# Layer-norm statistics of the second stage: VectorE's statistics instruction in place of sums and squares

### What does this kernel compute?

```python
z = layer_norm(_ln_c(x), ln_pair_g, ln_pair_b)
A = sigmoid(z @ gate1_w + gate1_b) * (z @ linear1_w + linear1_b) * m
B = sigmoid(z @ gate2_w + gate2_b) * (z @ linear2_w + linear2_b) * m
G = sigmoid(z @ gate_w + gate_b)
vals = einsum('bikc,bjkc->bijc', A, B)
x2 = x + G * (layer_norm(vals, ln_out_g, ln_out_b) @ out_w + out_b) * m
t = _ln_t(x2)                                             # over the 64 channels of each token
Wx = batch_norm(t @ W.T)                                  # mean and variance over all tokens
y_t = sigmoid(Wx_t + y_(t-1) @ V.T)                       # scan over 1024 steps
out = x2 + y
```

### Which lines change?

Both layer norms of the second stage get mean and variance from `bn_stats`. One instruction reads two groups of 64 channels, element by element in turn (channel 0 of both, channel 1 of both, and so on), so that what it returns for its even and for its odd elements are the mean and the sum of squared deviations of either group. Eight instructions of 128 elements serve one block. The half sums, the means made from them, ScalarE's squares and the sums of squares go; GpSimd subtracts the mean where it added its negative, and waits for its own centred block before it scales. VectorE's order in a step is rearranged.

```diff
         a_rows = wide[:, 4096:6144].rearrange("p (g f i) -> p g f i", g=2, f=CG)
         a_in_rows = sem("a_in_rows")
         vals = big[:].rearrange("p (s j c) -> p s j c", s=2, c=C)
-        v_sums, v_neg, x_sums, x_neg = (small[:, 2 * n:2 * n + 2, :] for n in range(4))
-        sums2_vx = small[:, 8:10, :]
+        stats_vx = small[:, 0:12, :].rearrange("p a b -> p (a b)")
+        stats = stats_vx.rearrange("p (s a r f) -> p s a r f", s=2, a=2, f=6)
+        moments = stats_vx.rearrange("p (s a g f) -> p s a g f", s=2, a=2, f=3)
         var_vx, once_vx, twice_vx = (psum[:, 7, n * 2 * GRP:(n + 1) * 2 * GRP] for n in range(3))
         copy_vx, y_vx = (small[:, n:n + 2, :].rearrange("p a b -> p (a b)") for n in (12, 16))
         root_vx = small[:, 18:22, :].rearrange("p (s a) g -> p s a g", s=2)
...
                         after(act, wx_done, 2 * e - 2)
                         act.activation(x2_turned[:, u, :], psum[:, 2:4, :].rearrange("p a b -> p (a b)"),
                                        ACT.Copy).then_inc(x_turned, 1)
-                    it, u = lag(it0, u0, 3, UM)
-                    if exists(it, u, UM, NB):
-                        e = UM * it + u
-                        act.wait_ge(x_centred, e + 1)
-
-                        after(act, x_sum2, e)
-                        act.activation(squares[:, 1, :], x2_centred[:, u, :], ACT.Square).then_inc(x_squares, 1)
-                    it, u = it0, u0
-                    if exists(it, u, UM, NB):
-                        e = UM * it + u
-                        act.wait_ge(v_centred, e + 1)
-                        after(act, v_sum2, e)
-                        act.activation(squares[:, 0, :], centred[:, u, :], ACT.Square).then_inc(v_squares, 1)
                     if more:
 
                         t = UM * it0 + u0
...
 
             @block.vector
             def _(dve):
-                dve.memset(sums2_vx, 1.0).then_inc(roots, 1)
+                dve.memset(stats_vx, 1.0).then_inc(roots, 1)
                 dve.wait_ge(roots, 1)
 
                 def body(it0, u0, more):
...
                             return
                         base = CHM * (t - 1) + 1
                         if first == 0:
-                            after(dve, x_sum2, t - 3 if not isinstance(t, int) else min(t - 3, NB))
-                            after(dve, v_sum2, t if not isinstance(t, int) else min(t, NB))
+                            after(dve, x_stats, ROWS * (t - 3 if not isinstance(t, int) else min(t - 3, NB)))
+                            after(dve, v_stats, ROWS * (t if not isinstance(t, int) else min(t, NB)))
 
                             after(dve, v_normed, t - 2 if not isinstance(t, int) else min(t - 2, NB))
                             after(dve, x_normed, t - 5)
-                            dve.tensor_scalar(var_vx, sums2_vx.rearrange("p a g -> p (a g)"), V_SCALE / C, EPS * V_SCALE,
-                                              ALU.mult, ALU.add).then_inc(roots, 1)
+                            dve.tensor_scalar(var_vx, moments[:, 1 - u0].rearrange("p a g f -> p (a g) f")[:, :, 2],
+                                              V_SCALE / C, EPS * V_SCALE, ALU.mult, ALU.add).then_inc(roots, 1)
                         rsqrt_in_psum(dve, roots, base + 1, var_vx, once_vx, twice_vx, copy_vx, y_vx,
                                       root_vx[:, u0].rearrange("p a g -> p (a g)"), max(first, 1), last)
 
-                    def sum_x2(h):
+                    def stats_x2(h):
 
                         it, u = lag(it0, u0, 3, UM)
                         if exists(it, u, UM, NB):
...
                                 dve.wait_ge(x2_ready, e + 1)
 
                                 after(dve, x_centred, e - 1)
-                            half = slice(h * ROWS, (h + 1) * ROWS)
-                            dve.tensor_reduce(x_sums[:, u, half], groups(x2[:, u, :])[:, half, :], AX_X,
-                                              ALU.add).then_inc(x_sum, 1)
-
-                    def mean_x2():
-
-                        it, u = lag(it0, u0, 3, UM)
-                        if exists(it, u, UM, NB):
-                            dve.wait_ge(x_sum, 2 * (UM * it + u) + 2)
-                            dve.tensor_scalar(x_neg[:, u, :], x_sums[:, u, :], -1.0 / C, None, ALU.mult).then_inc(x_mean, 1)
-
-                    def sum_vals(h):
+                            for r in range(4 * h, 4 * h + 4):
+                                dve.bn_stats(stats[:, u0, 1, r, :], x2[:, u, r * P:(r + 1) * P].rearrange(
+                                    "p (t c) -> p c t", t=2)).then_inc(x_stats, 1)
+
+                    def stats_vals(h):
                         it, u = it0, u0
                         if exists(it, u, UM, NB):
                             e = UM * it + u
...
                                 dve.wait_ge(quad_out, (e // NCG) * (2 * NCG) + 2 * NCG)
 
                                 after(dve, v_centred, e - 1)
-                            dve.tensor_reduce(v_sums[:, u, h * ROWS:(h + 1) * ROWS], vals_block(e)[:, h], AX_X,
-                                              ALU.add).then_inc(v_sum, 1)
-
-                    def mean_vals():
-                        it, u = it0, u0
-                        if exists(it, u, UM, NB):
-                            dve.wait_ge(v_sum, 2 * (UM * it + u) + 2)
-                            dve.tensor_scalar(v_neg[:, u, :], v_sums[:, u, :], -1.0 / C, None, ALU.mult).then_inc(v_mean, 1)
+                            tokens = vals_block(e)[:, h].rearrange("p (r t) c -> p r c t", t=2)
+                            for r in range(4):
+                                dve.bn_stats(stats[:, u, 0, 4 * h + r, :], tokens[:, r]).then_inc(v_stats, 1)
 
                     def batch_statistics(q):
                         it, u = lag(it0, u0, 6, UM)
...
                                               ALU.add).then_inc(x2_ready, 1)
 
 
-                    it, u = lag(it0, u0, 4, UM)
-                    if exists(it, u, UM, NB):
-                        dve.wait_ge(x_squares, UM * it + u + 1)
-                        dve.tensor_reduce(sums2_vx[:, 1, :], groups(squares[:, 1, :]), AX_X, ALU.add).then_inc(x_sum2, 1)
-                    it, u = lag(it0, u0, 1, UM)
-                    if exists(it, u, UM, NB):
-                        dve.wait_ge(v_squares, UM * it + u + 1)
-                        dve.tensor_reduce(sums2_vx[:, 0, :], groups(squares[:, 0, :]), AX_X, ALU.add).then_inc(v_sum2, 1)
-                    sum_x2(0)
                     deviations(0, 0)
-                    sum_x2(1)
+                    stats_x2(0)
                     deviations(1, 1)
-                    sum_vals(0)
+                    stats_x2(1)
                     deviations(2, 2)
-                    mean_x2()
+                    batch_statistics(0)
                     deviations(3, 3)
-                    sum_vals(1)
-                    deviations(4, 4)
-                    batch_statistics(0)
-                    deviations(5, 5)
-                    mean_vals()
-                    deviations(6, 6)
-                    deviations(7, 7)
-                    deviations(8, 8)
-                    deviations(9, 9)
+                    stats_vals(0)
+                    deviations(4, 5)
+                    stats_vals(1)
+                    deviations(6, 9)
                     gate()
                     batch_statistics(1)
                     residual()
...
                     it, u = lag(it0, u0, 3, UM)
                     if exists(it, u, UM, NB):
                         e = UM * it + u
-                        pool.wait_ge(x_mean, e + 1)
+                        pool.wait_ge(x_stats, ROWS * e + ROWS)
 
                         after(pool, x_normed, e - 1)
-                        pool.tensor_tensor(groups(x2_centred[:, u, :]), groups(x2[:, u, :]), spread_over(x_neg[:, u, :]),
-                                           ALU.add).then_inc(x_centred, 1)
+                        pool.tensor_tensor(groups(x2_centred[:, u, :]), groups(x2[:, u, :]),
+                                           spread_over(moments[:, u0, 1, :, 1]), ALU.subtract).then_inc(x_centred, 1)
                     it, u = it0, u0
                     if exists(it, u, UM, NB):
                         e = UM * it + u
-                        pool.wait_ge(v_mean, e + 1)
+                        pool.wait_ge(v_stats, ROWS * e + ROWS)
                         after(pool, v_normed, e - 1)
 
                         pool.sem_inc(taken, 1)
...
                         for h in range(2):
                             last = pool.tensor_tensor(
                                 groups(centred[:, u, :])[:, h * ROWS:(h + 1) * ROWS, :], cols[:, h],
-                                spread_over(v_neg[:, u, h * ROWS:(h + 1) * ROWS]), ALU.add)
+                                spread_over(moments[:, u, 0, h * ROWS:(h + 1) * ROWS, 1]), ALU.subtract)
                         last.then_inc(v_centred, 1)
```

(12 more changed lines are left out.)

### Where does the old version spend its time?

The page is one execution under the profiler, slowest core; times in us unless marked ns, Lnnn a source line. Parts: engine busy times, 40 slices in busy tenths (PEclk is TensorE's granted clock), DMA queues, the critical chain, the costliest instruction groups (busy, mean ns, idle before and its releaser), DMA issues. The chain is left out here.

```text
span 928.8 us, 16409 instructions
## 1 busy us (share of the span) xinstructions
PE 703.7 (76%) x4302; PEld 505.6 (54%) x4303; DVE 688.1 (74%) x1874; ACT 507.6 (55%) x955; POOL 378.4 (41%) x292
## 2 busy tenths in 40 slices
PE   3767776677767775866788788888765765999995
PEld 1433333343333335866677677777654533787784
DVE  5787877677787770058988987888999985388784
ACT  2455644455455553655666766666545442455552
POOL 3343334243343310046666776666778750000000
PEclk9999979979799997988999999999988797599998
DMA  5378768766678998998999999999698878678843
GB/s 146 85 216 226 201 182 227 208 185 195 182 219 230 297 292 282 378 362 320 351 348 360 371 359 362 353 363 359 211 323 307 295 271 320 290 272 296 304 172 138
DMA packets 187788, 252.10 MB, mean 271 GB/s; under 512 B 7116, under 2 KB 138444, under 8 KB 179788
## 3 DMA queue, kind: packets, MB, share of 16 engines
q1 hardware_dynamic: 186828, 250.70, 79.9%
q10 hardware_dynamic: 896, 0.69, 0.3%
HBM read 150.70 MB, written 100.66 MB: 271 GB/s over the span
## 5 line engine op out<-in xcount | busy, mean ns | idle before, releaser
L592 PE MATMUL psum<-w_proj,rows_turned 64*128 64x320 f32 x1024 | 197.4, 504 | 47.8 <-DVE x L482 14.6
L592 PEld LDWEIGHTS psum<-w_proj,rows_turned 64*128 64x128 f32 x1024 | 91.5, 203 | 143.6 <-DVE x L482 43.2
L541 ACT ACTIVATE two_gates<-psum 128x384 f32<-128x384 f32 x176 | 82.7, 492 | 107.0 <-PE psum L592 105.0
L521 POOL TENSOR_TENSOR normed<-centred,small 128x1008 f32<-128x1008 f32 x32 | 60.0, 1875 | 162.8 <-DVE small L117 162.8
L1027 PE MATMUL psum<-wide 128*128 128x128 f32 x896 | 109.7, 283 | 18.2 <-ACT wide L1111 18.2
L1027 PEld LDWEIGHTS psum<-wide 128*128 128x128 f32 x896 | 107.0, 199 | 19.3 <-issue 19.0
L864 PE MATMUL psum<-squares,v_t 128*128 128x128 f32 x560 | 105.8, 318 | 4.9 <-DVE psum L898 3.3
L882 ACT ACTIVATE squares<-psum 128x128 f32<-128x128 f32 x280 | 70.8, 277 | 66.3 <-PE psum L864 65.9
L1067 PE MATMUL psum<-w_out,turned 128*128 128x128 f32 x512 | 71.7, 298 | 41.1 <-ACT turned L1131 41.1
L1067 PEld LDWEIGHTS psum<-w_out,turned 128*128 128x128 f32 x512 | 65.9, 207 | 66.7 <-ACT turned L1131 66.7
L1333 POOL TENSOR_TENSOR centred<-big,small 128x512 f32<-128x512 f32 x64 | 65.3, 1042 | 86.9 <-DVE small L1237 86.9
(11 more groups left out here) (147 smaller groups left out, 1345.8 us busy)
## 6 DMA issues: line engine op xcount, KB each, us to landing
x_in<-in_x SPq DMA_DIRECT2D x64, 512.0 KB, 6.1
pair<-ab_scratch SPq DMA_DIRECT2D x28, 1024.0 KB, 8.7
wide<-ab_scratch SPq DMA_DIRECT2D x28, 1024.0 KB, 10.4
x_in<-g_scratch SPq DMA_DIRECT2D x32, 512.0 KB, 6.4
x_scratch<-x SPq DMA_DIRECT2D x32, 512.0 KB, 6.9
wx_scratch<-wide SPq DMA_DIRECT2D x30, 512.0 KB, 10.4
g_scratch<-two_gates SPq DMA_DIRECT2D x22, 512.0 KB, 3.4
ab_scratch<-x SPq DMA_DIRECT2D x11, 1024.0 KB, 6.7
```

The costliest lines, as they stand in the source:

```text
L541: act.activation(gates[u % 3][:, r, :].rearrange("p (t g) -> p t g", t=2), psum[:].rearrange("p a b -> p (a b)")[:, bank * 512:(bank + 2) ...
L592: last = pe.matmul(psum[:, bank + par, 0:PROJ], rows_turned[rows, u % 2, r, :], w_proj[rows, weight_places[par]], start=True, stop=True)
```

### How long did it take before?

| | before |
|---|---|
| median of 3 runs | 939.43 us (935.17 to 942.88) |
| profiled execution, its own time | 930.63 us |
| its span in the profile | 928.8 us |
| mean granted TensorE clock | 0.911 |
| busy: PE / DVE / ACT / POOL | 703.7 / 688.1 / 507.6 / 378.4 us |

### Faster or slower?

The kernel now needs 1.6% more time.

| | before | after |
|---|---|---|
| median | 940.23 us (935.17 to 942.88, 4 runs) | 955.05 us (951.03 to 955.57, 4 runs) |
| ratio | | 1.0164, 95% interval 1.0122 to 1.0206 |
| span of the profiled execution | 928.8 us | 949.1 us |

A forecast was written before the change was run, and what follows sets the result against it. Transfers were taken to bound the stretch with products, VectorE with a two-step chain the steps after. Eight steps at about 1 us plus 3 us from draining and start gave about 11 us saved: 928 us, range 916 to 941.

The forecast's parts named there:

- statistics that read at the half rate: Interleaved reads in the second stage: 0.41 us per instruction, VectorE 0.9 us per step slower, kernel about 948 us.
- the path: After the products: a chain through GpSimd and TensorE, 20.46 us per two steps, crosses VectorE's shortened part once, saving about 1 us per step.
- The price of the statistics: Second stage, VectorE: sixteen instructions of 0.27 us add 4.4 us per step against 5.6 removed, saving about 1.2, up to 2.
- a bound after the products: Second stage once products are over: VectorE, busy 48.89 of 50 us, is the bound together with a two-step chain.
- forecast 8 us after the products and 3 us elsewhere: Eight steps after the products save 8 us; draining the pipeline and the less saturated start save 3; about 11 us together.
- bound by transfers: Second stage while products run, about 400 to 650 us: DMA busy 0.99 at 362 GB/s, so VectorE's saving is worth little.

### Why was the prediction wrong?

The prediction was 928 us with a range of 916 to 941; the time was 955.05, against 940.23 before. Slower by over 1% had a chance of 0.14, but for another reason: statistics that read at half the rate, which would have cost VectorE time. VectorE's time fell.

- **Main cause.** The change put the batch statistic of the projected block ahead of the eight statistics of `vals` in VectorE's order. VectorE takes its instructions in turn, so its wait for the projected half (3.17 us in one step) also held back the statistics, and with them GpSimd's centring, its scaling, TensorE's transposes and the next projected half. This loop now takes about 12 us (12.01 in one step). Before, the same loop took 10.15 us, as long as VectorE's work in a step, and a step took 10.25 us. With that one line moved behind the statistics the kernel took 925.75 us in place of 955.05; with the old sums and squares and the batch statistic moved ahead of the half sums it took 949.48 us, against 939.89.

- **The step that failed** is the path. The prediction took the chain of waits through VectorE, GpSimd and TensorE to come round once in two steps and to cross VectorE's shortened part once on the way, which made it 1 us per step faster; it came round in one step, 1.65 us slower. The prediction took the kernel before's chain for the new one, and left out that the diff also reorders VectorE's step. The batch statistic stood behind the half sums before, with only the mean between it and GpSimd's block (1.50 us); now all eight statistics are in between (3.12 us). The difference, 1.62 us, is nearly the whole growth of the step, from 10.25 to 11.90 us, as the loop had no slack before. The Trainium skill says on "PSUM — Partial Sum Buffer", section "Engine vs sequencer instructions", that VectorE's queue is strictly first in, first out. The trace agrees: the first statistic started at 694.29 us, right after the batch statistic of 693.59, and not in the 3.17 us that VectorE stood idle ahead of that one.

- **The price of the statistics was nearly right.** A statistics instruction of 128 elements was put at 0.27 us; it shows as 282 ns, and four in a row take 0.88 us, so from start to start 0.20 us. Sixteen, in four such groups, then fill about 3.5 us, not the 4.4 of the prediction. VectorE's busy time fell by 61.1 us, 1.9 us for each of 32 blocks: the prediction counted 1.2, and up to 2 if neighbours overlap, which they do. The feared half rate of the interleaved reads, 0.41 us each, did not occur.

- **VectorE was a bound after the products**, as the prediction said: 48.89 us busy of 50, with the loop above as long as its work. So its saving had a value once the loop was cut: with the batch statistic behind the statistics a step took 9.23 us, about 1 us less than before, and the kernel was 1.35% faster (interval 0.6 to 2.1%). Of the forecast 8 us after the products and 3 us elsewhere, its profiled execution shows 8.6 us between the last load for products and the last residual and 1.7 in the stretch ahead of that. VectorE was then no longer full (44.73 us of 50), and its chain passed, among others, through two stores of projected blocks (11.54 and 10.39 us). The old sums with the batch statistic moved behind the mean of `vals` brought nothing (943.00 us, although there that mean was stretched by 0.54 us a step; without this it would be about the 10.2 us of before, which is worked out, not run). The forecast gain was there, and the new order took more than it.

- **What happened in the stretch with products stays open.** The prediction called it bound by transfers (DMA share 0.99), so that VectorE's saving would be worth little there. In the profiled executions it took 255.6 us before and 260.8 with the change; 253.9 with the batch statistic behind the statistics and 258.8 with it between their halves; with the old sums, 262.9 with the batch statistic first and 262.1 with it last. In one window of 50 us the share and the rate were 0.99 and 362 GB/s before, 0.97 and 358 with the change, 1.00 and 367 with the batch statistic behind. With the new instruction the stretch follows the order, and the loads could pass a delay on, as in this kernel they are issued only when earlier products are done. But the old sums with the batch statistic last do not fit in, and each figure is of one execution, where runs of the kernel before alone lie between 931.65 and 944.95 us.

### What carries over to other kernels?

Where engines take their instructions in order, an instruction's place is part of its price: read from the diff what now stands behind which wait, and follow whether that wait hangs on the very work it holds back. Work whose operands are ready belongs ahead of an instruction that waits for another engine's last step. When an engine's busy time falls and the kernel gets slower with no engine full, look in the chain for a loop that comes back in one step.

### What did the runs show of the hardware that was not expected?

- The same small VectorE instruction (16 numbers times a constant, from SBUF to SBUF) took 164 ns where GpSimd was waiting for it. Where it fell into GpSimd's centring it took 417 ns on average in the kernel before, and 954 ns with the old sums and the batch statistic behind the mean; with the batch statistic ahead of the half sums, where GpSimd had mostly finished by then, 190 ns. In one step of the kernel with the 954 ns it started at 695.27 us and ended within 0.1 us of GpSimd's instruction (694.34 to 696.24), while a half sum of 512 elements under the same GpSimd instruction kept its 0.69 us. The Trainium skill states on "SBUF — State Buffer", section "Who interferes with whom", that VectorE and GpSimd have a port pair in common which `tensor_scalar`, as this mean is, can take in some modes and `tensor_reduce`, as the half sum is, never takes, and that whoever issues first holds it for the whole instruction, so that the other blocks. The trace agrees with that. The kernel with the statistics instruction has no such mean any more.

- The statistics instruction reading two groups alternately, 256 bytes apart, needed 0.20 us from start to start for 128 elements, and one of 512 contiguous elements took 689 ns. Alone it took 282 ns, where the cost per element of the contiguous sums gave an estimate of 0.27 us: a halved rate (0.41 us) is ruled out, a small cost of the stride is not.

- With the batch statistic between the two halves of the statistics of `vals`, TensorE's part of the loop ran at either level of the clock, granted 1.00 (2.4 GHz) or 0.50 (1.2 GHz), in neighbouring steps, after 2.85 and 3.48 us of idle time: the same eight transposes took 1.10 or 1.96 us, and steps of 9.5 and 11.2 us took turns.
